# Straight code for the ordering of edges, slots summed as a tree, and a normalised input made before the first layer

## The edit

- Slots: the sum over 40 buckets, which was an addition, a product and a reduction over 6,400 elements per partition, becomes 40 operations on 160 elements and a tree of additions, two of them on GpSimd. The table of groups is computed on GpSimd; the copies of source and destination on ScalarE go behind the splitting of the weights.
- Ordering: the loop of 160 columns is written out on TensorE, ScalarE and VectorE, so that every index and every awaited value is a constant.
- Decoding: GpSimd clears two quarters of `pairs` instead of three, and begins after the keys are decoded; ScalarE clears the fourth behind its terms. Splitting the first four coefficients moves from VectorE and GpSimd to ScalarE and VectorE, in halves. The statistics of `x` are computed here.
- First layer: `h` is computed at the end of `build_pairs`. The block that normalised goes. Products of `h` and of the table's count column, fp32 before, are products of bf16 halves, and `h` is transposed in bf16 halves.

```diff
-STRIDE = 20
+STRIDE = 4
...
+            pool.wait_ge(sem["group_compared"], 1)
+            nc.gpsimd.tensor_tensor(group_past[:, 0:2, :], group_past[:, 0:2, :], group_past[:, 2:4, :],
+                                    ALU.add).then_inc(sem["group_compared"], 1)
+            pool.wait_ge(sem["group_compared"], 2)
+            nc.gpsimd.tensor_tensor(group_blk[:, :], group_past[:, 0, :], group_past[:, 1, :],
+                                    ALU.add).then_inc(sem["group_compared"], 1)
+            pool.wait_ge(sem["group_compared"], 3)
+            nc.gpsimd.tensor_copy(pg.block_of_group[:, :], group_blk[0:1, :])
+            nc.gpsimd.tensor_copy(pg.block_of_tile[:, :].rearrange("p (g k) -> p g k", k=TG),
+                                  group_blk[:, :].rearrange("p (g a) -> p g a", a=1).broadcast_to([P, NG, TG]))
+            pool.wait_ge(sem["quarter_slots"], 2)
+            nc.gpsimd.tensor_tensor(pg.bucket_slot[:, 0:QUARTER, :], pg.bucket_slot[:, 0:QUARTER, :],
+                                    pg.bucket_slot[:, QUARTER:2 * QUARTER, :], ALU.add).then_inc(sem["slots_added"], 1)
+            pool.wait_ge(sem["slots_added"], 1)
+            pool.wait_ge(sem["quarter_slots"], 3)
+            nc.gpsimd.tensor_tensor(pg.bucket_slot[:, 0:QUARTER, :], pg.bucket_slot[:, 0:QUARTER, :],
+                                    pg.bucket_slot[:, 2 * QUARTER:3 * QUARTER, :], ALU.add)\
+                .then_inc(sem["slots_added"], 1)
...
-            for n, at in ((0, slice(0, EARLY)), (1, slice(EARLY, EC))):
-                ends = pg.late_ends if n else pg.edge_record[0:EP, 0:EARLY, SRC:SRC + 2]
-                if n == 0:
-                    act.wait_ge(sem["record_in"], 32)
-                nc.scalar.copy(ends[:, :, 0], ints[:, 0, at])
-                nc.scalar.activation(ends[:, :, 1], ints[:, 1, at], ACT.Identity, bias=pg.ones[0:EP, 0:1])
             nc.scalar.copy(weight[:, 0:EARLY], pg.edge_record[0:EP, 0:EARLY, SMALL + WEIGHT])
...
+            for n, at in ((0, slice(0, EARLY)), (1, slice(EARLY, EC))):
+                ends = pg.late_ends if n else pg.edge_record[0:EP, 0:EARLY, SRC:SRC + 2]
+                nc.scalar.copy(ends[:, :, 0], ints[:, 0, at])
+                nc.scalar.activation(ends[:, :, 1], ints[:, 1, at], ACT.Identity, bias=pg.ones[0:EP, 0:1])
...
-            link(nc.vector.tensor_tensor(rank[:, :, :], rank[:, :, :], over_j(shift[0:EP, :]), ALU.add))
-            link(nc.vector.tensor_tensor(pg.bucket_slot[:, :, :].rearrange("p j b -> p b j"), rank[:, :, :],
-                                         mine[:, :, :], ALU.mult))
-            link(nc.vector.tensor_reduce(slot[:, :], pg.bucket_slot[:, :, :], AX.X, ALU.add))
+            for b in range(BUCKETS):
+                last = nc.vector.scalar_tensor_tensor(out=pg.bucket_slot[:, b, :], in0=rank[:, b, :],
+                                                      scalar=shift[0:EP, b:b + 1], in1=mine[:, b, :],
+                                                      op0=ALU.add, op1=ALU.mult)
+                if b % QUARTER == QUARTER - 1:
+                    last.then_inc(sem["quarter_slots"], 1)
+            dve.wait_ge(sem["quarter_slots"], BUCKETS // QUARTER)
+            dve.wait_ge(sem["slots_added"], 2)
+            link(nc.vector.tensor_tensor(pg.bucket_slot[:, 0:QUARTER, :], pg.bucket_slot[:, 0:QUARTER, :],
+                                         pg.bucket_slot[:, 3 * QUARTER:4 * QUARTER, :], ALU.add))
+            left = QUARTER
+            while left > 2:
+                half = left // 2
+                link(nc.vector.tensor_tensor(pg.bucket_slot[:, 0:half, :], pg.bucket_slot[:, 0:half, :],
+                                             pg.bucket_slot[:, left - half:left, :], ALU.add))
+                left -= half
+            link(nc.vector.tensor_tensor(slot[:, :], pg.bucket_slot[:, 0, :], pg.bucket_slot[:, 1, :], ALU.add))
...
-            link(nc.vector.tensor_scalar(group_blk[:, :], group_no[:, :], last_group[:, 0:1], None, ALU.is_ge))
-            for b in range(1, NB - 1):
-                link(nc.vector.scalar_tensor_tensor(out=group_blk[:, :], in0=group_no[:, :],
-                                                    scalar=last_group[:, b:b + 1], in1=group_blk[:, :],
-                                                    op0=ALU.is_ge, op1=ALU.add))
-            nc.vector.tensor_copy(pg.block_of_group[:, :], group_blk[0:1, :])
-            for k in range(TG):
-                nc.vector.tensor_copy(pg.block_of_tile[:, :].rearrange("p (g k) -> p g k", k=TG)[:, :, k],
-                                      group_blk[:, :])
-
-            link(nc.vector.tensor_scalar(reached[:, :], item_last[:, :], pg.lane_no[:, 0:1], None, ALU.is_le))
-            nc.vector.tensor_reduce(bucket_of[:, :], reached[:, :], AX.X, ALU.add).then_inc(sem["tables_made"], 1)
...
-            pool.wait_ge(placed, 1)
+            pool.wait_ge(decoded, 1)
             pairs = pg.pairs[:, :, :, :].rearrange("p s n d -> p (s n d)")
             size = pairs.shape[1] // 4
-            for n in range(1, 4):
+            for n in range(1, 3):
                 nc.gpsimd.memset(pairs[:, n * size:(n + 1) * size], 0.0)
-            pool.wait_ge(high_early, 1)
-            nc.gpsimd.tensor_tensor(pg.pair_rest[:, :, 0:BASES].rearrange("p t n -> p n t"), coef[:, :, :],
-                                    pg.pair_high[:, :, 0:BASES].rearrange("p t n -> p n t"), ALU.subtract)
...
-            with pe.Fori(0, EC // STRIDE) as i:
+            for i in range(EC // STRIDE):
...
-            with act.Fori(0, EC // STRIDE) as i:
+            for i in range(EC // STRIDE):
...
+            act.wait_ge(x_var, 1)
+            nc.scalar.sqrt(x_sd[:, :], x_sd[:, :]).then_inc(x_root, 1)
...
+            nc.scalar.activation(pairs[:, 3 * size:], pg.ones[:, 0:1].broadcast_to([P, size]), ACT.Copy, scale=0.0)
             for m in range(2):
+                act.wait_ge(coefs_made, m + 1)
+                at = slice(2 * m, 2 * m + 2)
+                nc.scalar.copy(pg.pair_high[:, :, at].rearrange("p t n -> p n t"), coef[:, at, :]).then_inc(high_early, 1)
...
-            with dve.Fori(0, EC // STRIDE) as i:
+            for i in range(EC // STRIDE):
...
+            dve.wait_ge(pg.x_in, 16)
+            for b in range(NB):
+                last = nc.vector.bn_stats(out=pg.x_stats[:, b, :], in_=pg.x[:, b, :])
+            last.then_inc(x_chain, 1)
+            dve.wait_ge(x_chain, 1)
+            for b in range(NB):
+                last = nc.vector.bn_aggr(out=x_mv[:, b, :], in_=pg.x_stats[:, b, :])
+            last.then_inc(x_chain, 1)
+            dve.wait_ge(x_chain, 2)
+            nc.vector.tensor_scalar(x_sd[:, :], x_mv[:, :, 1], EPS, None, ALU.add).then_inc(x_var, 1)
...
+            dve.wait_ge(x_root, 1)
+            nc.vector.reciprocal(pg.x_rs[:, :], x_sd[:, :]).then_inc(x_chain, 1)
+            dve.wait_ge(x_chain, 3)
+            nc.vector.scalar_tensor_tensor(out=pg.x_nmr[:, :], in0=x_mv[:, :, 0], scalar=-1.0, in1=pg.x_rs[:, :],
+                                           op0=ALU.mult, op1=ALU.mult)
+            dve.wait_ge(comp_in, 32)
+            for n in range(BASES):
+                last = nc.vector.tensor_scalar(coef[:, n, :], masks[:, first, :],
+                                               comp[:, 0, first * BASES + n:first * BASES + n + 1], None, ALU.mult)
+            link(last)
+            dve.sem_inc(decoded, 1)
...
-            dve.wait_ge(comp_in, 32)
-            for k, r in enumerate(RELS_IN_ORDER):
-                for n in range(BASES):
-                    c = comp[:, 0, r * BASES + n:r * BASES + n + 1]
-                    if k == 0:
-                        last = nc.vector.tensor_scalar(coef[:, n, :], masks[:, r, :], c, None, ALU.mult)
-                    else:
+            for m in range(2):
+                for k, r in enumerate(RELS_IN_ORDER[1:]):
+                    for n in range(2 * m, 2 * m + 2):
+                        c = comp[:, 0, r * BASES + n:r * BASES + n + 1]
                         last = nc.vector.scalar_tensor_tensor(out=coef[:, n, :], in0=masks[:, r, :], scalar=c,
                                                               in1=coef[:, n, :], op0=ALU.mult, op1=ALU.add)
-                link(last)
-            nc.vector.tensor_copy(pg.pair_high[:, :, 0:BASES].rearrange("p t n -> p n t"), coef[:, :, :])\
-                .then_inc(high_early, 1)
+                    if k == RELS - 2:
+                        last.then_inc(coefs_made, 1)
+                    else:
+                        link(last)
+            for m in range(2):
+                at = slice(2 * m, 2 * m + 2)
+                dve.wait_ge(high_early, m + 1)
+                nc.vector.tensor_tensor(pg.pair_rest[:, :, at].rearrange("p t n -> p n t"), coef[:, at, :],
+                                        pg.pair_high[:, :, at].rearrange("p t n -> p n t"), ALU.subtract)
...
+            for b in range(NB):
```

(127 more changed lines are left out.)

## What the kernel has to compute

```python
# layer 0: mean over neighbours
h = relu(layernorm(x))                                  # 625 x 512
neighbor_mean = segment_sum(h[src], dst) / max(count, 1)
x = x + concat([h, neighbor_mean]) @ W.T + b            # W: 512 x 1024
# layer 1: two relational convolutions, 8 relations, 4 bases
m = sum_b comp[edge_type, b] * (h @ basis_b)[src] * edge_weight
agg = segment_sum(m, dst);  out = agg + bias + h @ loop
# layers 2 and 3: edge MLPs whose edges are read in order of dst
```

## The kernel as it stood

| what | value |
|---|---|
| median of the timed runs | 2427.84 us |
| the profiled execution: time, span of its trace | 2443.93 us, 2442.2 us |
| busy share PE, DVE, ACT, POOL | 85%, 75%, 58%, 52% |
| placing of edges, first work to last | 5.2 to 69.9 us |
| ordering, the 160 columns | 71.7 to 270.7 us |
| ordering, decoding of keys and coefficients | 271.3 to 317.9 us |
| building of pairs, its last work | 513.8 us |
| normalisation for the first layer | 515.2 to 533.4 us |
| first layer, its first matmul | 533.7 us |

### Profiler output for the unedited kernel

The page is one execution under the profiler, slowest core; times in us unless marked ns, Lnnn a source line. Parts: engine busy times, 40 slices in busy tenths (PEclk is TensorE's granted clock), DMA queues, the critical chain, the costliest instruction groups (busy, mean ns, idle before and its releaser), DMA issues. The chain is left out here.

```text
span 2442.2 us, 38939 instructions
## 1 busy us (share of the span) xinstructions
PE 2087.2 (85%) x11291; PEld 1137.6 (47%) x11410; DVE 1827.6 (75%) x3717; ACT 1417.6 (58%) x2251; POOL 1259.0 (52%) x1060
## 2 busy tenths in 40 slices
PE   0567568888998886999999998799999999999965
PEld 0334257764665553444444445345555554555422
DVE  8658979965333344999999984699999999999723
ACT  2558667742112222444444442699999999999731
POOL 0572367741881004333333311588888888888530
PEclk9758889988999996999999999999999999999987
DMA  3310010010214324433333311332222222222000
GB/s 127 142 27 8 0 53 0 0 56 30 75 40 120 110 73 149 122 94 99 88 89 99 93 36 53 111 111 76 76 74 77 73 77 73 75 75 74 12 0 21
DMA packets 81554, 170.20 MB, mean 70 GB/s; under 512 B 17379, under 2 KB 43222, under 8 KB 80450
## 3 DMA queue, kind: packets, MB, share of 16 engines
q0 software_dynamic: 35840, 98.88, 14.9%
q1 hardware_dynamic: 45624, 70.25, 8.7%
HBM read 144.93 MB, written 23.98 MB: 69 GB/s over the span
## 5 line engine op out<-in xcount | busy, mean ns | idle before, releaser
L831 PE MATMUL e_two_ps<-w,e_first 128*128 128x512 bf16 x1342 | 407.8, 382 | 4.1 <-issue 0.2
L593 POOL DMA_INDIRECT sorted_records<-edge_record,slot_row x160 | 209.9, 1312 | 123.8 <-POOLq L731 60.2
L831 PE MATMUL e_two_ps<-w,e_first_low 128*128 128x512 bf16 x685 | 261.9, 382 | 0.6
L1678 POOL TENSOR_TENSOR e_first_low<-e_first 128x1024 bf16<-128x1024 f32 x88 | 250.3, 2844 | 21.8 <-DVE e_first L1869 21.8
L1683 POOL TENSOR_TENSOR e_msg_low<-e_act 128x1024 bf16<-128x1024 f32 x88 | 225.8, 2566 | 58.0 <-DVE e_act L1881 56.8
L1515 ACT ACTIVATE u_msg<-u_t,slot_record 128x128 f32<-128x128 f32 x528 | 172.9, 391 | 97.7 <-DVE u_t L1554 88.3
L2174 POOL DMA_INDIRECT e_got<-src_table,e_idx x176 | 186.7, 1061 | 70.4 <-POOL e_idx L2168 34.8
L1434 POOL DMA_INDIRECT u_got<-up_table,u_idx x176 | 168.9, 960 | 76.8 <-issue 42.9
L831 PEld LDWEIGHTS e_two_ps<-w,e_first 128*128 128x128 bf16 x1408 | 134.9, 98 | 150.2 <-issue 4.9
L1480 PE MATMUL u_sum_ps<-u_msg,u_hot 128*125 128x512 f32 x352 | 189.8, 621 | 15.4 <-DVE u_msg L1571 14.8
L635 PE MATMUL pairs_ps<-cell_high,src_hot 128*128 128x144 bf16 x1180 | 154.1, 228 | 43.7 <-POOL cell_rest L659 22.0
(11 more groups left out here) (349 smaller groups left out, 5275.3 us busy)
## 6 DMA issues: line engine op xcount, KB each, us to landing
conv_w<-in_L_gnn_basis_dram SPq DMA_DIRECT2D x8, 1024.0 KB
sorted_records<-pairs SPq DMA_DIRECT2D x5, 1408.0 KB, 10.9
edge_record<-in_edge_floats_dram SPq DMA_DIRECT2D x2, 3125.0 KB
later_w<-in_L_gnn_W_dram SPq DMA_DIRECT2D x6, 1024.0 KB
attr_parts<-h SPq DMA_DIRECT2D x22, 256.0 KB, 2.1
e_attrT<-attr_parts SPq DMA_DIRECT2D x44, 128.0 KB
e_dst_all<-dst_row SPq DMA_DIRECT2D x44, 125.0 KB
pairs<-in_edge_floats_dram SPq DMA_DIRECT2D x1, 3125.0 KB
```

The source lines that it names most:

```text
L593: pg.nc.gpsimd.indirect_dma_start(out=pg.sorted, out_offset=bass.IndirectOffsetOnAxis(ap=pg.slot_row[:, j:j + 1], axis=0), in_=pg.edge_rec ...
L831: last = nc.tensor.matmul(out, lhsT, rhs, start=(n == 0), stop=(n == len(pairs) - 1))
L1678: nc.gpsimd.tensor_tensor(first_low[:, r % 2, 2 * u:2 * u + 2, :], full, upper(full), ALU.subtract).then_inc(low1, 1)
```

## Timing with the edit

The kernel now needs 2.8% less time.

The changed kernel took 2358.37 us (median of four runs, 2354.62 to 2359.37) against 2426.38 us of the kernel before on the same chip: ratio 0.9717, 95% interval 0.97 to 0.9734. In a later set of runs the same kernel's ratio was 0.9775 (0.9758 to 0.9793), 54 us less; that difference is part of the finding.

The account below looks back on a forecast made before the run. Up to the first layer each stage was taken to wait at its barrier for its slowest engine, so savings pass on whole. Terms 6.4 + 10 + 6.5 - 1 + 12 = 34 us gave 2394 us, range 2372 to 2416.

Parts of the forecast that it names:

- fewer register instructions may help there: The 160 columns, beside scatters: writing the loop out saves register instructions, counted as 10 us of the possible 40.
- 1.5 us a column: The 160 columns: pace read beside scatters, 20 activations in 10 us, against 0.86 us a column without scatters.
- the half clock: The 160 columns: TensorE at half clock, listed with the 1.5 us a column beside scatters.
- no engine is full beside the scatters: The 160 columns: beside scatters no engine is fully busy, with 20 activations in 10 us.
- Placing: Stage before the columns: about 6.4 us less, no more, from VectorE's shorter slot sum, until SyncE becomes the end.
- SyncE's sends: Placing: SyncE sends blanks and x once the records have landed, until 63.5 us, which becomes the end.
- The tree of slot sums: Placing: the tree replacing VectorE's slot sum, which lasted from 38.7 to 65.0 us, should take about 16 us.
- Decoding: Decoding: later clearing saves VectorE about 16 us, 4 us go to x's statistics; the stage gains 6.5 us.
- ScalarE becomes the last: Decoding: ScalarE with its terms and two fills ends last, near 311 us, in place of the subtraction's end at 317.9.
- First layer and normalisation: First layer: the dropped block and bf16 means instead of twenty fp32 matmuls in 11.3 us save about 12 us.
- h at the end of the building: Building of pairs: computing h at its end costs 1 us.
- The strongest way to slower: Written-out code fetched anew: all 160 columns at 1.5 us, ordering 240 us instead of 199, time 2445 us; slower 0.03.

## Looking back

### Why the prediction was wrong: right where it summed work, five times too small in the columns

**The main cause, and the term that failed.** For the 160 columns the prediction took 10 us off, "fewer register instructions may help there", of a possible 40. The profiles show 55.4 us, 198.9 down to 143.5. What was lost before, and came back, is time in which VectorE waited for late reports: beside the scatters, which are GpSimd's indirect DMAs, TensorE's increment of the semaphore that frees a slot came 4.3 us after the end of the column's last matmul on average, and in the first profile of the written-out kernel every recorded one came 0.014 us after it. With the loops put back on all three engines, in a later set of runs, the changed kernel was only 18 us (ratio 0.9925) faster than before, and its columns took 200.5 us; by that, about 50 of the timed 68 us come from writing out (an estimate across two sets of runs). When the changed kernel was run again, on a chip where the kernel before took 2437.09 us, it was 54 us faster, its columns took 165.0 us, and writing out comes to about 36 us. At that ratio of 0.9775 the time would have been 2373 us (an estimate), just inside the forecast range; the larger gain of the first runs takes it out.

Two readings failed. The first is the size of what could be won. The prediction's 1.5 us a column came from one window of ten microseconds with 20 activations of ScalarE, three to a column. Over the whole stretch beside the scatters, 92 to 198 us, there were 61 columns in 106 us, 1.74 us each. Windows of the kernel before and then of the changed one (us, busy us and instructions of TensorE, its weight loads, VectorE, ScalarE, GpSimd, then granted clock, DMA share, GB/s):

```profile
80.00:85.00 5.00, 4.02 (x28) 2.09 (x28) 4.04 (x19) 4.47 (x16) 4.09 (x4) 1.00 0.43 141
84.00:88.00 4.00, 1.66 (x12) 0.61 (x9) 1.39 (x6) 1.46 (x5) 3.39 (x3) 1.00 0.44 133
85.00:90.00 5.00, 2.13 (x12) 0.98 (x12) 2.69 (x12) 2.72 (x9) 3.78 (x5) 0.81 0.36 109
90.00:95.00 5.00, 3.06 (x16) 1.57 (x14) 2.93 (x11) 2.24 (x8) 4.09 (x4) 0.50 0.15 31
```

```profile
80.00:85.00 5.00, 4.01 (x30) 2.37 (x30) 5.00 (x26) 5.00 (x18) 4.09 (x4) 1.00 0.45 144
85.00:90.00 5.00, 3.83 (x30) 2.45 (x30) 5.00 (x23) 5.00 (x19) 4.09 (x4) 1.00 0.38 117
90.00:95.00 5.00, 3.82 (x30) 2.22 (x28) 5.00 (x24) 5.00 (x19) 3.78 (x5) 1.00 0.13 25
```

They also show what came first: from 84 to 88 us TensorE is already down to 1.66 busy us of 4 while the granted clock is 1.00, and the clock drops to 0.50 (the 1.2 GHz level) only after that. The prediction listed the half clock as a condition of the stretch; its onset here follows the stall. Nor does the half clock hold the columns to 1.74 us: from 139.10 to 141.07 us, at 0.50, their last matmuls end 0.98 us apart.

The second is what the columns waited for. The prediction read that no engine is full beside the scatters, and left it there. The waits of the kernel before in that stretch say more (us in total, times, longest):

```profile
DVE pair_lane_hot L523 <- PE pair_slots_ps L463: 40.7, 33, 2.1
DVE pair_lane_hot L523 <- remote: 8.2, 8, 1.4
...
PEld pair_slots_ps L460 <- issue: 32.0, 23, 2.2
PEld pair_slots_ps L460 <- DVE pair_key_hot L528: 26.1, 20, 2.0
```

VectorE waits for TensorE and TensorE for VectorE, though a ring of four slots lies between them. (For 32.0 us TensorE's weight loads waited for nothing that the profile shows, which stays unexplained.) The timeline shows how the two can wait for each other:

```profile
120.49 0.64 DVE L528 TENSOR_SCALAR pair_key_hot<-iota_lane,pair_lane,key_part 125x128 f16<-125x128 bf16 x2
123.07 0.25 DVE L523 TENSOR_SCALAR pair_lane_hot<-iota_lane,pair_lane 125x128 bf16<-125x128 bf16 x1 [1.94 <-PE pair_slots_ps L463]
...
117.00 0.80 PE L463 MATMUL pair_slots_ps<-pair_tile_hot,pair_weight_hot 125*128 125x236 bf16 x3
117.59 0.60 PE L460 MATMUL pair_slots_ps<-pair_tile_hot,pair_key_hot 125*128 125x236 bf16 x2
117.98 0.80 PE L463 MATMUL pair_slots_ps<-pair_tile_hot,pair_weight_hot 125*128 125x236 bf16 x3
...
121.72 0.80 PE L463 MATMUL pair_slots_ps<-pair_tile_hot,pair_weight_hot 125*128 125x236 bf16 x3
```

The column that VectorE begins at 123.07 us needs the slot of four columns earlier, whose last matmul ends at 117.80 us, and every column before it has ended by 122.52. Yet VectorE idles. The trace's semaphore events give the reason; in this kernel all 160 of this kind are recorded and can be counted off against the columns: the increment for the column that ended at 117.80 comes at 122.93 us, 5.13 us late, and VectorE starts 0.138 us behind it. From 92 to 198 us VectorE starts 0.14 us (median) after the increment for the slot that it needs, and the increments are 4.3 us late on average (median 4.9). A ring of four with such a delay turns slowly: 0.14 us, 2.3 us from VectorE's start to the end of the column's last matmul, and 4.3 us of delay make 6.7 us for four columns, 1.7 each; 1.74 were measured. Of the last 80 columns, from 201 us on with hardly a scatter left, all increments but one were 0.014 us behind the matmul.

So the loss was in the reports of TensorE's completed columns, not in any engine's work. Of such reports beside the scatters, 58 of 63 were late in the kernel before, 57 of 62 with the loops put back, 75 of 89 in the written-out kernel when it gained 54 us, 0 of 90 when it gained 68. In the latter every column ran at VectorE's and ScalarE's own pace, 0.91 us. The Trainium skill, Perfetto Trace Analysis, section Tensor Engine Instruction (MATMUL, LD_WEIGHTS), says that a matmul's end in the profile is estimated and its semaphore update is pushed once PSUM has acknowledged all bytes: such a gap can't be seen in the matmul's own row. The trace agrees, with 0.014 us of gap without scatters and 4.3 us beside them. That TensorE itself was simply that late isn't the whole of it: at 136.57, 136.64 and 136.71 us three columns' reports came 0.07 us apart, and no two columns end less than 0.50 us apart.

These three also tie the delay to the scatters. They came in one of the two pauses that GpSimd makes in its scatters:

```profile
134.95 1.19 POOL L593 DMA_INDIRECT sorted_records<-edge_record,slot_row  x1 [0.30 <-issue]
138.93 1.20 POOL L593 DMA_INDIRECT sorted_records<-edge_record,slot_row  x1 [2.79 <-issue]
```

The three columns had ended at 131.56, 134.35 and 135.34 us. Once they were reported, the next reports were 0.014 us behind their matmuls again, and VectorE began columns at 136.72, 137.53, 138.32 and 139.13 us without a wait. The eight other kernels with late reports (the loops on all three engines, also with VectorE's row of lane numbers in PSUM, the three with loops of one turn, the two with one engine's loop, and the changed kernel in its second set of runs) show the same in both pauses: the reports held back come within about 0.2 us, 0.07 us apart, and those behind them are punctual until the scatters resume. The moments of late reports follow the scatters too: of 547 late ones in these nine kernels, between scatters less than 1.6 us apart, 4 came 0.3 to 0.5 or 1.0 to 1.2 us after a scatter's start; of 134 punctual ones in the two profiles without late reports, 17 did.

The late report comes first, and the wait behind it. In the kernel before, the first late one is that of the column that ended at 82.38 us, 2.13 us late at 84.51 us, and VectorE's first wait beside the scatters ends 0.14 us after it; in each of the nine kernels with late reports one stands before VectorE's first such wait. The half clock alone makes no report late: in the written-out kernel with that row in PSUM the granted clock averaged 0.81 from 92 to 198 us, and none was.

Writing out shortened the delay. Where VectorE waited, the report was 5.0 us late on average in the kernel before. On one chip it was 5.3 us late with all three loops put back and 2.7 with loops of one turn, which had become straight code but for one jump; on another it was 3.8 with VectorE's loop alone, 3.1 with TensorE's and 2.6 in the written-out kernel. In the first profile of the written-out kernel the delay was gone.

Why writing out does that is measured, and not explained. A loop on VectorE alone cost 23 us, one on TensorE alone 4 (within the intervals), all three about 36, by the ratios on two chips; with one jump left the kernel was 25 to 31 us faster than with the loops on the same chip. A loop costs next to nothing where no scatters run (0.86 us a column against 0.83 to 0.84). VectorE's reading of the row from SBUF, beside GpSimd's use of SBUF, isn't the reason: with the row in PSUM its operations kept their spacing beside the scatters, but with loops a column still took 1.80 us there against 1.27 without scatters, and 53 of 59 reports were late; written out it took 1.26, none of 55 was late, and the kernel was 39.5 us faster. VectorE's results still went to SBUF there. Why loops lengthen the delay, and why the same program had late reports in one set of runs and none in another, stays open; scatters taken out from beside the columns, a deeper ring, and ScalarE's loop alone weren't tried.

**Placing: 6.4 us forecast, 4.4 measured (69.9 to 65.5 us).** The forecast had SyncE's sends as the end of the stage, at 63.5 us. SyncE ended at 63.75 us, but VectorE ended later, at 65.5. The tree of slot sums was taken as 16 us of VectorE's work; it took 24, since VectorE waited 7.14 us for GpSimd. GpSimd's first addition of 1,600 elements took 9.24 us beside VectorE's forty operations, the second of the same shape 3.55 us. The Trainium skill, SBUF — State Buffer, section Who interferes with whom, says that a VectorE instruction with two SBUF inputs contends with a GpSimd instruction that reads SBUF; the trace agrees, 9.24 against 3.55 us.

**Decoding: 6.5 us forecast, 4.6 measured.** The forecast's own ends, 317.9 and 311 us, give 6.9 us and not 6.5. VectorE's integer operations, which had waited for GpSimd's clearing, fell from 6.14 us to 0.28, as forecast, and ScalarE's part ended 40.2 us behind the last column, where 40.3 was forecast (311 against 270.7). The step that missed is "ScalarE becomes the last": VectorE's subtractions need what ScalarE splits, and end 2.4 us behind it.

**First layer and normalisation: 12 us forecast, 12.0 measured; h at the end of the building, 1 us forecast, 0.6 measured.** Fifteen bf16 matmuls of 5.44 us, later 3.56, replace twenty of fp32 in 11.30.

**The strongest way to slower** (written-out code fetched anew, 1.5 us a column throughout) didn't happen: without scatters the written-out columns took 0.83 to 0.84 us, beside them 0.91 to 1.14.

So the terms outside the columns, 24 us forecast, were 21 in the profiles and 18 us with the loops put back. The miss is the one term that was guessed instead of read.

### What to carry to other kernels

When no engine is full in a stretch and two engines each wait for the other across a ring of slots, compare the moment a slot's last reader ended with the moment its writer started. If that lies several slots back (here 5.1 us), the loss is in the signalling round, and up to the whole distance to the stretch without it can come back: here 1.74 us a column against 0.86, over the mean of the whole stretch and not of one window. Treat a gain in such a round as uncertain in size: the same program got 68 us in one set of runs and 54 in another.

### What the runs showed of the hardware

- TensorE's increment of a semaphore followed the reported end of its matmul by 0.014 us as a rule, and by 3.6 to 5.7 us (8 of 10 late ones) beside 1.19 us indirect DMAs of GpSimd issued every 1.49 us, while increments of VectorE and ScalarE in the same stretch followed by 0.01 us where they are recorded.
- In a pause of those indirect DMAs the increments held back came within 0.2 us, 0.07 us apart, and the next were 0.014 us behind their matmuls; this in both pauses of all nine kernels with late increments.
- TensorE's granted clock followed the stall and didn't lead it: 1.00 from 84 to 88 us, when TensorE was already down to 1.66 busy us of 4, and 0.50 from 90 us on.
- VectorE's one-hot comparisons from an fp32 row in PSUM took 1.27 us a column instead of 0.84, which cost the written-out kernel 38.5 us of columns (203.5 against 165.0 us, on two chips).
